# Token generation of a small vision tower shared by VectorE and GpSimd, with VectorE operands in PSUM and most weights transposed behind the chunks

**Profile.** One profiled execution on the slowest core, in us unless ns is written; L12 is line 12 of the kernel. 1 busy time (PEld: TensorE's weight loads), 2 busy tenths in 40 slices (PEclk: granted clock), 3 DMA queues, 4 the chain that ended last, 5 costly groups with the idle time before them and its releaser, 6 DMA issues.

```text
span 675.8 us, 11973 instructions
## 1 busy us (share of the span) xinstructions
PE 554.7 (82%) x4341; PEld 436.5 (65%) x4341; DVE 476.5 (71%) x989; ACT 271.7 (40%) x595; POOL 196.5 (29%) x295
## 2 busy tenths in 40 slices
PE   3547272648878999999989999999999999985997
PEld 3447272336655777677857776777777677853776
DVE  6998981223877978697669758885978697586552
ACT  5982221223354454254415433543454264324320
POOL 2000000222554254324432433344254324035000
PEclk9967777779988999999989999999999999977799
DMA  8701212010001000000100010000000000000000
GB/s 262 215 0 33 48 33 48 1 16 16 1 1 17 0 1 15 18 1 1 18 18 1 1 32 1 1 0 16 1 1 1 17 0 1 2 16 0 2 16 16
DMA packets 29916, 15.11 MB, mean 22 GB/s; under 512 B 18536, under 2 KB 28448, under 8 KB 29856
## 3 DMA queue, kind: packets, MB, share of 16 engines
q1 hardware_dynamic: 29856, 14.30, 8.4%
HBM read 10.11 MB, written 4.19 MB: 21 GB/s over the span
## 4 chain that ended last, share of the span: by engine, by line
PE 39%; DVE 36%; issue 14%; ACT 6%; POOL 4%; DVEq 0%; DMA 0%; SPq 0%; POOLq 0%; ACTq 0%
PE bank L1447 10%; PE bank L1439 10%; PE bank L1609 5%; DVE arena L1154 3%; PE bank L1407 3%; DVE arena L1070 3%; PE bank L1431 3%; DVE arena L1197 2%; PE bank L1466 2%; DVE arena L1224 2%; PE bank L1519 2%; DVE arena L1216 2%; DVE arena L1041 2%; ACT arena L907 2%; PE bank L1642 2%
## 5 line engine op out<-in xcount | busy, mean ns | idle before, releaser
L1439 PE MATMUL bank<-arena,weightsT 128*128 128x256 f32 x640 | 154.9, 393 | 5.9 <-DVE arena L1154 5.0
L1447 PE MATMUL bank<-weightsT,arena 128*128 128x256 f32 x576 | 137.0, 388 | 15.3 <-DVE arena L1258 7.7
L1439 PEld LDWEIGHTS bank<-arena,weightsT 128*128 128x128 f32 x640 | 121.4, 195 | 32.6 <-issue 8.1
L1447 PEld LDWEIGHTS bank<-weightsT,arena 128*128 128x128 f32 x576 | 109.3, 193 | 36.8 <-issue 8.8
L615 POOL TENSOR_SCALAR shift<-meanvar 128x2 f32<-128x2 f32 x40 | 7.7, 191 | 230.7 <-DVE meanvar L1098 161.8
L652 POOL TENSOR_TENSOR arena<-arena,xT 128x512 f32<-128x512 f32 x40 | 46.6, 1190 | 96.5 <-DVE arena L1197 96.5
L1431 PE MATMUL bank<-ident,arena 128*128 128x128 f32 x224 | 36.3, 289 | 28.4 <-issue 14.6
L1407 PE MATMUL bank<-arena 128*64 128x32 f32 x1024 | 35.1, 235 | 28.0 <-DVE arena L1070 28.0
L1258 DVE COPY_PREDICATED arena<-above,bank 128x256 f32<-128x256 int32 x128 | 46.0, 437 | 14.8 <-ACT arena L907 14.8
L1154 DVE SCALAR_TENSOR_TENSOR arena<-arena,vec,xT 128x256 f32<-128x256 f32 x32 | 42.1, 1374 | 16.0 <-POOL arena L640 16.0
L1407 PEld LDWEIGHTS bank<-arena 128*64 128x64 f32 x1024 | 34.7, 153 | 28.4 <-issue 28.3
(11 more groups left out here) (178 smaller groups left out, 912.9 us busy)
## 6 DMA issues: line engine op xcount, KB each, us to landing
generated_tokens<-out_sb SPq DMA_DIRECT2D x16, 128.0 KB, 2.7
tokens_in<-generated_tokens SPq DMA_DIRECT2D x16, 128.0 KB, 2.9
out<-out_sb SPq DMA_DIRECT2D x8, 256.0 KB, 2.1
arena<-in_x SPq DMA_DIRECT2D x2, 512.0 KB, 4.8
arena<-in_L_attn_qkv_w SPq DMA_DIRECT2D x1, 768.0 KB, 7.4
arena<-in_L_ffn_w_gate SPq DMA_DIRECT2D x1, 768.0 KB, 8.7
arena<-in_L_ffn_w_up SPq DMA_DIRECT2D x1, 768.0 KB, 10.4
arena<-in_L_ffn_w_down SPq DMA_DIRECT2D x1, 768.0 KB, 9.8
```

The source lines that it names most:

```text
L1439: last = mm(bank2(b)[:, ft, :], w(name, kt, c0 + ft * P, P), x[:, kt, :], start=(kt == 0), stop=(kt == FT - 1))
L1447: last = mm(bank2(b)[:, tt, :], x(kt, tt), w(name, kt, 0, D), start=(kt == 0), stop=(kt == kts - 1))
```

**Timings so far.**

| | before |
|---|---|
| median of 3 runs | 678.15 us (676.3 to 679.39) |
| the profiled execution | 677.54 us, span 675.8 us |
| busy over the span | TensorE 554.7 us (82%), VectorE 476.5 (71%), ScalarE 271.7 (40%), GpSimd 196.5 (29%) |
| low powers of the first 128 tokens | VectorE from 24.07 to 39.8 us |
| high powers, all 256 tokens | VectorE from 39.83 to 49.9 us |
| first chunk's matmuls | start at 54.82 us |
| low powers of the second 128 tokens | VectorE from 68.47 to 84.2 us |
| last chunk's matmuls | end at 106.42 us |
| first matmul of the layers | 121.01 us |
| GpSimd between 7 us and 114 us | two memsets, 1.05 us |

**Reference program.**

```python
h = _L0_tok_ref(log_dt, inv_A_real, A_imag, B_ri, x, 256)      # x: (8, 256, 64, 2) -> h: (8, 256, 256)
h = h + attention(layernorm(h)); h = h + channel_mix(layernorm(h))
h = h + lion_attention(layernorm(h)); h = h + gated_mlp(layernorm(h))

def _L0_tok_ref(log_dt, inv_A_real, A_imag, B_ri, C_ri, L):
    dt = jnp.exp(log_dt)                                       # (256,)
    A = -jnp.exp(inv_A_real) + 1j * A_imag                     # (256, 64)
    B = B_ri[..., 0] + 1j * B_ri[..., 1]
    C = C_ri[..., 0] + 1j * C_ri[..., 1]                       # x, (8, 256, 64)
    dtA = A * dt[:, None]
    dA = (1.0 + dtA / 2) / (1.0 - dtA / 2)
    V = jnp.exp(jnp.log(dA)[:, :, None] * jnp.arange(L))       # dA ** l, l < 256
    K = 2.0 * jnp.einsum('chn,hnl->chl', C * B[None], V).real
    return K
```

**Modification.** GpSimd makes the high powers of the first 128 tokens and the `cross` product of every chunk; VectorE makes the low powers, the high powers of the other 128 tokens and the `pb` product. Each of these VectorE operations reads or writes PSUM: the tables are read where TensorE leaves them, a scratch result sits in a bank, and ScalarE copies a chunk's `e1` to a bank first (`copy_e`). Low powers are made in smaller portions between the products. Six weight groups are turned before the chunks; the other 15 and the vectors come behind them, while the dequantization stays among the chunks. Banks are assigned by role.

```diff
@@ -157,22 +158,39 @@
     USES[_seg] = [sum(1 for _k in range(_n) if _k % RING == b) for b in range(NB)]
 
 
-PRE = ([f"c{k}" for k in range(2 * 2 * B // 4)] + ["low0", "start", "w0", "w1", "low1", "w2", "low2", "w3", "low3", "w4",
-                                                  "high5", "w5", "high6", "w6", "high7"]
-       + [f"w{k}" for k in range(7, W_GROUPS)] + ["vec"])
-PRE_N = {name: n for n, name in enumerate(PRE)}
-PRE_ALL = len(PRE)
+EARLY_W = 6
+PRE = ([f"c{k}" for k in range(2 * 2 * B // 4)] + ["low0", "start", "w0", "low1", "w1", "low2", "w2", "low3", "w3",
+                                                  "w4", "w5", "high5", "high6", "late", "high7"])
+CHUNK_NAMES = [f"chunk{i}" for i in range(CHUNKS)]
+POST = ["vec"] + [f"w{k}" for k in range(EARLY_W, W_GROUPS)]
 TABLES = ["low0", "start", "low1", "low2", "low3", "high5", "high6", "high7"]
-assert len(PRE_N) == PRE_ALL
-
-USED_A = [sum(1 for _k in range(PRE_ALL) if _k % NB == b) for b in range(NB)]
-USED_M = [sum(1 for _k in range(PRE_ALL + CHUNKS) if _k % NB == b) for b in range(NB)]
+
+
+TURN, E_BANKS, OUT, LATE_BANK, TA_BANK, POST_TURN = (4, 5), (4, 5), (0, 1), 6, 7, (2, 3, 6)
+PRE_AT, USED_E = {}, None
+_used, _turn, _post = [0] * NB, 0, 0
+for _name in PRE + CHUNK_NAMES + POST:
+    if _name.startswith("low"):
+        _b = int(_name[3:])
+    elif _name == "late":
+        _b = LATE_BANK
+    elif _name in CHUNK_NAMES:
+        USED_E = USED_E or list(_used)
+        _b = OUT[int(_name[5:]) % 2]
+    elif _name in POST:
+        _b = POST_TURN[_post % 3]
+        _post += 1
+    else:
+        _b = TURN[_turn % 2]
+        _turn += 1
+    _used[_b] += 1
+    PRE_AT[_name] = (_b, _used[_b])
+USED_M = _used
 
 
 def pre(n):
 
-    n = PRE_N[n] if isinstance(n, str) else PRE_ALL + n
-    return n % NB, n // NB + 1
+    return PRE_AT[n if isinstance(n, str) else f"chunk{n}"]
 
 
...
@@ -414,36 +436,33 @@
             return arena[a][:, c:c + n]
 
         nat = {}
-        for name, o, i in WEIGHTS:
+        for name, o, i in WEIGHTS[4:] + WEIGHTS[:4]:
+            if name == "qkv":
+                qt = arena[0][:, flat[0]:flat[0] + T * LO].rearrange("p (t l) -> p t l", t=T)
+                q01 = arena[0][:, flat[0] + T * LO:flat[0] + T * LO + 2 * T].rearrange("p (l t) -> p l t", l=2)
             nat[name] = carve(0, (o // P) * i)
-        pbuf = arena[0][:, 0:4 * TC * B * HI]
-        qt = [carve(0, HALF_T * LO).rearrange("p (t l) -> p t l", t=HALF_T), arena[1][:, 0:HALF_T * LO]
-              .rearrange("p (t l) -> p t l", t=HALF_T)]
-        flat_qt = arena[0][:, flat[0] - HALF_T * LO:flat[0]]
-        ta = carve(0, 1024)
-        q01 = carve(0, 2 * T).rearrange("p (l t) -> p l t", l=2)
 
...
-        pn = flat_qt[:, 0:LOW * 256].rearrange("p (k t d n) -> p k t d n", k=LOW, t=TT, d=2)
-        b_nat = flat_qt[:, 1024:1280].rearrange("p (t n c) -> p t n c", t=TT, c=2)
-        bq = flat_qt[:, 1280:1536].rearrange("p (t c n) -> p t c n", t=TT, c=2)
-        bz = flat_qt[:, 1536:1792].rearrange("p (t c n) -> p t c n", t=TT, c=2)
-        half_t = [ta[:, i * P:(i + 1) * P].rearrange("p (t n) -> p t n", t=TT) for i in range(8)]
-
-        low_tables = sb("low_tables", [P, LOW, 2, T])
-        twice_re = [low_tables[:, k, 0, :] for k in range(LOW)]
-        size = [low_tables[:, k, 1, :] for k in range(LOW)]
-        z_high = {6 + i: k_in[i][:, :, :] for i in range(2)}
+
+        scratch = sb("scratch", [P, 2560])[:, :]
+        pn = scratch[:, 0:LOW * 256].rearrange("p (k t d n) -> p k t d n", k=LOW, t=TT, d=2)
+        b_nat = scratch[:, 1024:1280].rearrange("p (t n c) -> p t n c", t=TT, c=2)
+        bq = scratch[:, 1280:1536].rearrange("p (t c n) -> p t c n", t=TT, c=2)
+        bz = scratch[:, 1536:1792].rearrange("p (t c n) -> p t c n", t=TT, c=2)
+        tb = scratch[:, 1024:2048]
+        e_bank = [banks[b][:, 0:TC * HI].rearrange("p (t a) -> p t a", t=TC) for b in E_BANKS]
+        z_high = {6 + i: scratch[:, 2048 + i * 256:2048 + (i + 1) * 256].rearrange("p (c t) -> p c t", c=2) for i in range(2)}
+        pool_t = [scratch[:, i * 192:(i + 1) * 192] for i in range(4)]
 
         def product_buffer(i):
-            return pbuf[:, i * 2048:(i + 1) * 2048].rearrange("p (t b a) -> p t b a", t=TC, b=B)
+            return arena[1][:, i * 2048:(i + 1) * 2048].rearrange("p (t b a) -> p t b a", t=TC, b=B)
 
         pb = [product_buffer(i) for i in range(2)]
         cross = [product_buffer(2 + i) for i in range(2)]
@@ -596,12 +615,47 @@
                 link(pl.memset(xT[u][:, :, :], 0.0))
             pl.memset(neg_half[:, :], -0.5).then_inc(consts_made, 1)
 
-            for name in PRE:
-                b, v = pre(name)
-                pool.wait_ge(emptied[b], v)
+            def high_powers(j):
+
+                for k in (6, 7):
+                    a = 1 << (k - 5)
+                    ts = slice(j * QUARTER, (j + 1) * QUARTER)
+                    zr, zi = (z_high[k][:, c, ts].unsqueeze(2).to_broadcast([P, QUARTER, a - 1]) for c in range(2))
+                    x1, x2 = e1[:, ts, 1:a], e2[:, ts, 1:a]
+                    t1, t2, t3, t4 = (x[:, 0:QUARTER * (a - 1)].rearrange("p (t a) -> p t a", t=QUARTER)
+                                      for x in pool_t)
+                    pl.tensor_tensor(t1, x1, zr, ALU.mult)
+                    pl.tensor_tensor(t2, x2, zi, ALU.mult)
+                    pl.tensor_tensor(t3, x2, zr, ALU.mult)
+                    link(pl.tensor_tensor(t4, x1, zi, ALU.mult))
+                    pl.tensor_tensor(e1[:, ts, a + 1:2 * a], t1, t2, ALU.add)
+                    last = pl.tensor_tensor(e2[:, ts, a + 1:2 * a], t3, t4, ALU.subtract)
+                    if k == 6:
+                        link(last)
+                last.then_inc(e_by_pool, 1)
+                pool.wait_ge(e_by_pool, j + 1)
+
+            def cross_product(i):
+                if i >= 2:
+                    b, v = pre(i - 2)
+                    pool.wait_ge(full[b], v)
+                ts = slice(i * TC, (i + 1) * TC)
+                pl.tensor_tensor(cross[i % 2][:, :, :, 1:HI],
+                                 cbT[:, 1, :, ts].rearrange("p b t -> p t b").unsqueeze(3)
+                                 .to_broadcast([P, TC, B, HI - 1]),
+                                 e2[:, ts, 1:HI].unsqueeze(2).to_broadcast([P, TC, B, HI - 1]), ALU.mult)\
+                  .then_inc(cross_made, 1)
+
+            pool.wait_ge(high_copied, 3)
+            high_powers(0)
             for c in range(2):
-                last = pl.memset(cross[c][:, :, :, 0:1], 0.0)
-            last.then_inc(zeros_made, 1)
+                pl.memset(cross[c][:, :, :, 0:1], 0.0)
+            cross_product(0)
+            high_powers(1)
+            for i in range(1, CHUNKS):
+                if i == CHUNKS // 2:
+                    pool.wait_ge(e_by_dve, 1)
+                cross_product(i)
             pool.wait_ge(weights_in[0], 16)
 
 
...
@@ -728,49 +776,44 @@
                     last = ac.activation(q01[rows, :, :], bank2(b)[rows, :, :], ACT.Copy, scale=factor)
                 last.then_inc(emptied[b], 1)
 
-            def first_powers(h):
+            def first_powers():
                 b, v = pre("start")
                 act.wait_ge(emptied[b], v)
-                ac.activation(qt[h][:, :, 0:2], q01[:, :, h * HALF_T:(h + 1) * HALF_T].rearrange("p l t -> p t l"),
-                              ACT.Copy).then_inc(q_started, 1)
+                ac.activation(qt[:, :, 0:2], q01.rearrange("p l t -> p t l"), ACT.Copy).then_inc(q_started, 1)
 
             def high_table(k):
                 b, v = pre(f"high{k}")
                 act.wait_ge(full[b], v)
                 if k > 5:
-                    ac.activation(z_high[k], bank2(b), ACT.Copy)
+                    ac.activation(z_high[k], bank2(b)[:, :, 0:HALF_T], ACT.Copy)
                 a = 1 << (k - 5)
                 for e, rows, part, factor in ((e1, slice(0, NS), 0, 1.0), (e1, slice(NS, P), 1, 1.0),
                                               (e2, slice(0, NS), 1, -1.0), (e2, slice(NS, P), 0, 1.0)):
                     last = ac.activation(e[rows, :, a], bank2(b)[rows, part, :], ACT.Copy, scale=factor)
-                last.then_inc(emptied[b], 1)
+                last.then_inc(high_copied, 1)
+                act.wait_ge(high_copied, k - 4)
+                act.sem_inc(emptied[b], 1)
+
...
@@ -785,12 +828,34 @@
                 b, v = pre(i)
                 copy_out(ks[i % 2], b, v)
 
-            act.wait_ge(emptied[pre("vec")[0]], pre("vec")[1])
-            for i in range(CHUNKS):
+            def copy_e(i):
+                act.wait_ge(e_by_pool, min(i // 2 + 1, 2))
+                if i >= CHUNKS // 2:
+                    act.wait_ge(e_by_dve, 1)
+                if i >= 2:
+                    act.wait_ge(pb_made, i - 1)
+                ac.activation(e_bank[i % 2][:, :, 1:HI], e1[:, i * TC:(i + 1) * TC, 1:HI], ACT.Copy)\
+                  .then_inc(e_copied, 1)
+
```

(203 more changed lines are left out.)

3 lines of the change are left out of this document (removed).

**Outcome.** Run time went down by 3.6%.

| | before | after |
|---|---|---|
| median | 677.61 us (676.3 to 679.39, 4 runs) | 652.0 us (651.26 to 653.25, 4 runs) |
| ratio after / before | | 0.9637, 95% interval 0.9603 to 0.9671 |
| span of the profiled execution | 675.8 us | 651.0 us |
| last chunk's matmuls end | 106.42 us | 85.42 us |
| first statistics of the layers' input | 112.92 us | 93.34 us |

The kernel is 25.6 us faster. By the two profiles 19.6 us were won before the first statistics and 5.2 us behind them, where no step of the layers was changed. (The profiled execution of the kernel after took 652.75 us. The ratio in the table is the measured one with its interval; the quotient of the two medians is 0.962.)

What follows compares the result with a forecast made beforehand. VectorE bounds the first 113 us before the change, GpSimd after it, just ahead of TensorE. 678 - 20 (earlier last chunk) + 1 (late weight copies) = 659 us, 8 times in 10 between 652 and 669.

Steps and rivals of the forecast that it cites:

- VectorE sets the pace before 113 us: Token stage of the kernel before: VectorE sets the pace, TensorE idles 28.0 us of its chunk matmuls' time behind VectorE's products.
- the last chunk would end at 84 to 88 us: End of the token stage: last chunk at 84 to 88 us instead of 106.4, a gain of about 20 us.
- some 53 us of work: VectorE after the change: two low-power rounds of 15.7 us, 5 us of high powers, 16 us of products, ending about 77.
- GpSimd would then be the pace: Token stage after the change: GpSimd starts near 32 us, works 46, ends about 80 with short waits, just ahead of TensorE.
- an operand in PSUM is nearly free: VectorE's operations in the token stage: reading or writing PSUM was taken to cost nearly nothing.
- The way to a slower kernel that the forecast named: GpSimd and VectorE disturb each other, or GpSimd is far slower: at 9 us a cross product, about 692 us; slower 0.07.
- A GpSimd product was put at 4.4 us: GpSimd's cross product of 1792 elements: about 4.4 us at 2.45 ns an element, eight take 35 us.
- GpSimd was to start near 32 us: Start of GpSimd's work: when the third high table is copied, near 32 us (33.04 before).
- about 80 was forecast: End of GpSimd's work in the token stage: 32 + 46 = 78 us, about 80 with short waits for buffers.
- the 15 late weight groups fit behind the chunks at 0 to 2 us: ScalarE behind the chunks: about 9 us of copies fit the 9.4 us gap before the first norm, costing 0 to 2.
- The layers behind are unchanged: Layers after the token stage: no change in their time, so no term for them in the sum.

**Why the prediction was right, and where it was off.**

The main cause is that the token generation was split between two engines in such a way that they do not block each other. VectorE had set its pace and still does; the change took eight products of 2.0 us and half of the high powers from it, and the first statistics of the layers moved from 112.92 to 93.34 us. Both halves of the cause were measured. With the cross products alone given back to VectorE the kernel took 667.5 us instead of 652.0. With the split kept and only the operands of VectorE put back in SBUF it took 676.1 us, and made its tokens 3.1 us later than the kernel before: without the operands in PSUM, the split gains nothing in the token stage.

- That VectorE sets the pace before 113 us and that the last chunk would end at 84 to 88 us instead of 106.4: right, it ended at 85.42. That VectorE keeps some 53 us of work, from 24 to about 77 us: right, it worked from 25.72 to 79.17 us.
- That GpSimd would then be the pace: wrong. It was busy for 39.2 of the 50 us from 30 to 80, VectorE for 47.3, and the chain that ended last runs through VectorE up to 77.25 us. With the cross products given back, 16.4 us of work more on VectorE moved the first statistics by 13.9 us, nearly one for one.
- That an operand in PSUM is nearly free for VectorE: right as a cost for large operations (2.02 us for a product either way; 0.64 us instead of 0.42 for a low-power product of 256 elements that reads and writes PSUM). But the sum treated it as a detail, and it carries the gain. With both inputs in SBUF a VectorE product that began 0.13 us after a GpSimd product took 5.37 us instead of 2.0, the rest of the other's 3.63 us and then its own. The Trainium skill, SBUF — State Buffer, section Who interferes with whom, says that a VectorE instruction with two SBUF inputs contends with a GpSimd instruction that reads SBUF, that the ports they share are an exclusive lock, and that the order of issue decides who is blocked; the trace agrees, with these numbers. The way to a slower kernel that the forecast named, the two engines disturbing each other, is real, and the placing in PSUM is what kept it out.
- A GpSimd product was put at 4.4 us, from 2.45 ns an element of another broadcast multiply; it measured 3.64 us (2.03 ns an element). GpSimd was to start near 32 us and started at 34.17, behind ScalarE's table copies, and it waited 5.8 us for TensorE. Its last product ended at 80.81 us where about 80 was forecast, because these misses cancel: that is luck. The end of the chunks was met because VectorE's own work had been added up rightly and ends almost as late.
- That the 15 late weight groups fit behind the chunks at 0 to 2 us: right, as far as the trace shows. ScalarE copied them from 86.21 to 93.88 us, its first normalization came at 96.23. The forecast did not say what they would have cost in front: with them, the vectors and the dequantization there the kernel took 661.4 us, since the first products then waited 10.8 us for ScalarE.
- "The layers behind are unchanged" failed too, and it cost the number most: they took 5.2 us less by the profiles, which is most of the distance between the 659 us forecast and the 652.0 measured. The 652.0 us lie at the very edge of the range given, 652 to 669. About 3 us belong to the turn of the layers' loop. The kernel before idles there on TensorE for 2.18 us in one profile and 2.73 in another, and its granted clock, with a mean of 0.79 over these 6 us, is at the lower level of 1.2 GHz for a part of them; the changed kernel does not. Adding 24 idle instructions at the start of TensorE's stream of the kernel before took the idle time away, the instruction fetches from 38 to 29, and the time from 677.4 to 674.4 us, although its first transpose then began 1.3 us later. The Trainium skill, Runtime: NRT & Kernel Launch, section Instruction fetch mechanics, says that a taken branch whose target lies outside the current window of two pages waits until it is fetched. The trace agrees in the kernel before, with idle times of 2.18 and 2.73 us. It does not in the changed kernel, where the same loop turned with 29 fetches and no idle time, nor with 120 idle instructions more, where there were 38 fetches as well, 0.16 us idle at the turn and 653.3 us; there the measurement decides. So a second fetch of the loop alone did not cost.
- The other part, some 2.6 us near the end (4.5 in the second profile of the kernel before), is not explained. In the kernel before (both profiles, and the one with the idle instructions too) a half-rate stretch of the granted clock falls on some 16 small matmuls about 510 us after the first statistics, which then take 2.09 us instead of 1.15; in none of the profiles of the changed kernel and its variants. TensorE's work is the same up to there, and no run isolated it.

**What to carry to other kernels.**

Before an element-wise job is split between VectorE and GpSimd, look at where each VectorE input lies: with two inputs in SBUF the engines took turns (5.37 us for a product of 2.0), with one of them in PSUM they ran side by side at full length. Scratch results in a bank and a ScalarE copy of 0.36 us a chunk were enough to get there. Work that was hidden in front of a stage has to be looked at again when that stage starts earlier; here 15 weight groups, the vectors and the dequantization cost 9 us in front of the chunks. A table of idle times can name the wrong engine as the pace, as one wait before the first chunk (15.22 of 22.3 us here) outweighs all later ones; ask which engine is never idle. And when two kernels differ in the number of instructions ahead of a loop, part of their difference may be the loop's turn: compare that spot in both traces before crediting the change.

**What the runs showed of the hardware that was not expected.**

- How completely the engines exclude each other: GpSimd 72.75 to 76.38 us, VectorE's operation issued at 72.88 and ended at 78.25. It goes both ways: a GpSimd product that began 0.37 us after a VectorE product took 5.13 us instead of 3.64.
- Identical loop code took no fetch of instructions in its second round at one place in the stream (29 blocks in all) and was fetched again at another (38 blocks), and of the two placements with 38 only one left TensorE idle at the turn (2.18 and 2.73 us against 0.16).
